# A Mamba block on eight cores: the last twelve own scan steps in two halves, not the last eight, with a ring of twelve decays

## The chip, the cores and the metric

The kernel runs on the eight cores of one Trainium2 chip (trn2), each with its own share of the work and no exchange between them. The metric is the device time in microseconds of the slowest core. A core has TensorE (PE in the profile; PEld is its weight load), VectorE (DVE), ScalarE (ACT), GpSimd (POOL) and SyncE (SP, which here issues all DMAs). Each runs its own list of instructions in order and waits on semaphores for the others.

## The reference

Input x is 4 sequences of 1024 positions with 512 channels. A layer norm and a selective scan with 16 states per channel are added to x, then a feed-forward network with ternary weights and quantised activations:

```python
def _selective_scan(u, delta, A, Bm, Cm):
    deltaA = jnp.exp(delta[..., None] * A[None, None])
    deltaB_u = delta[..., None] * Bm[:, :, None, :] * u[..., None]
    def step(h, inp):
        dA, dBu, c = inp
        h = dA * h + dBu
        y = jnp.einsum('bdn,bn->bd', h, c)
        return (h, y)
    ...
x = x + _L0_attn_ref(_layernorm(x), ...)       # y + u * D_param
x = x + _L0_ffn_ref(_layernorm(x), w_fc, w_proj)

def bitlinear(x, w):          # twice in the FFN, with an exact gelu between
    xn = layer_norm(x)
    x_hat = absmax_quant(xn); w_hat = ternarize_weights(w)
    return jnp.einsum('bsd,od->bso', x_hat, w_hat)
```

## The kernel before

A core computes 512 positions (half of a sequence), its "own" part; the 512 positions ahead of them, the "lead", are run through only to get the state with which the own part begins (hst). Channels lie on partitions in ND = 4 groups of 128, positions along the free axis (CH = 512). With NS = 16 states there are STEPS = 64 own steps: step s is state n = s // 4 of channel group a = s % 4, over all 512 positions.

An own step passes through four engines. ScalarE makes the decay exp(delta * A) into a slot of the ring da (own decays: line 665; in the diff `decay`). TensorE makes the fill, delta * B * u, in a PSUM bank, either from a diagonal matrix (`by_diagonal`, line 956, states 3, 6, 9, 12) or by transposing what ScalarE scaled by B (`by_transpose`, line 964, from `scale_b`, line 685). VectorE scans decay and fill into a slot of hh (`scan`, line 1342). GpSimd multiplies by C into a slot of pp (`product`, line 543; a few are done by VectorE at line 1327), and TensorE transposes that product and sums it in y (`gather`, line 986).

The last SPLIT = 8 steps are scanned in two halves of 256 positions: first the first halves of all eight, then the second halves. The list `runs` holds this: 56 whole runs, 8 first halves, 8 second halves, RUNS = 72. SECOND = 64 is the number of the first second half. When all gathers up to run 63 are done, positions 0 to 255 of y are complete, and the feed-forward part of position tiles 0 and 1 begins while the second halves run: `add_x(0)`, `centre_x(0)`, `measure_x(0)`, `quantise_x(0)`, `transpose_x(0)`, `hi_x(0)`, `low_x(0)` (line 1400), and then the matmuls z(0, 0) (line 1073). ScalarE copies the state at position 255 from hh into hst for each first half ("carried", line 784).

What sets the order is the program text of each engine:

- TensorE, for run r: the fill of run r, then the gather of run r - BEHIND, with BEHIND = 3. From run 70 on the gather comes first. There are four fill banks; from SECOND on only the two of aux. z(0, 0) stands behind the gather of run RUNS - 3.
- VectorE, for run r: the scan, and then the product of run r - 1 if that is one of its own (PROD_BY_DVE: 6, 14, ..., 54, and 61, 63, 71). After run 66 the steps of tile 0 stand between the scans.
- ScalarE: all 64 decays, with the scaling by B for the next state between them; then two passes over weight pieces (`magnitudes_second`, line 760, pieces 6 and 7) among the copies into hst, and the load of the gelu table.

The rings give the waits. A scan needs hh free, that is, the product of run r - 4. The decay of own step s waits for the scan of step s - DA, with DA = 8. A first half from the fifth on waits for the copy of the half four earlier:

```python
if SECOND - SPLIT + 4 <= r < SECOND:
    dve.wait_ge(carried, r - 4 - (SECOND - SPLIT) + 1)
```

and the copies and passes on ScalarE stand thus, with ABS_AT_CARRY = {6: 0, 7: 3}:

```python
for j in range(SPLIT):
    for k in ABS_AT_CARRY:
        if j == ABS_AT_CARRY[k]:
            magnitudes_second(k)
    r = SECOND - SPLIT + j
    act.wait_ge(step_done, STEPS + r + 1)
```

Of the kernel before, what the change touches and what calls it, by code (L numbers as in the profile page):

```python
# [6 lines left out]
ACT = mybir.ActivationFunctionType  # L7
# [19 lines left out]
def build(nc, x_own, x_lead, wx_t, wdt_t, b_dt, a_log, d_param, w_pieces, out):  # L27
# [5 lines left out]
    ND = D // P  # L33
    NT = CH // P
    STEPS = NS * ND
# [5 lines left out]
    LEAD, OWN = 0, 1  # L41
# [31 lines left out]
    OWN_SCALED = [n for n in range(NS) if n not in OWN_DIAG]  # L73


    SPLIT = 2 * ND
    HALF_CH = CH // 2
    runs = [(s, 0, CH) for s in range(STEPS - SPLIT)]
    runs += [(s, lo, lo + HALF_CH) for lo in (0, HALF_CH) for s in range(STEPS - SPLIT, STEPS)]
# [6 lines left out]
    EARLY, LOW = 3, 2  # L86

    BS = 3
    DA = 8
    FILLS = 4  # L90
    LEAD_FILLS = 3

# [30 lines left out]
    with ExitStack() as ctx:  # L123
# [16 lines left out]
        neg_a = sb("neg_a", [P, ND, NS])  # L140
# [19 lines left out]
        ut = sb("ut", [P, 2, ND, CH])  # L160
# [13 lines left out]
        rs = sb("rs", [P, 2, NT])  # L174

        da = w[:, ND:WP, :].rearrange("p k f -> p (k f)").bitcast(F32).rearrange("p (r t) -> p r t", r=DA)

        ln_out = [pp[:, :, :].rearrange("p r t -> p (r t)"), work[OWN]]

# [214 lines left out]
        with nc.Block() as block:  # L394
# [193 lines left out]
            def _(act):  # L588
# [72 lines left out]
                def decay(g, a, n, source):  # L661
                    if g >= DA:

                        act.wait_ge(step_done, g - DA + 1)
                    nc.scalar.activation(da[:, g % DA], source, ACT.Exp, scale=neg_a[:, a, n:n + 1]).then_inc(exp_ready, 1)  # L665

                def decay_direct(k, a, n):

                    if k == 0:
                        act.wait_ge(z_ready, ND)  # L670
                    else:
                        act.wait_ge(step_done, step_of_direct[k - 1] + 1)
                    nc.scalar.activation(da_direct, dsum[:, a, 0:CH], ACT.Exp, scale=neg_a[:, a, n:n + 1]).then_inc(exp_ready, 1)  # L673
# [81 lines left out]
                def magnitudes_second(k):  # L755

                    act.wait_ge(raw_in[k], 16)
                    if k > CG:
                        act.wait_ge(abs_second, k - CG)
                    nc.scalar.activation(ut[:, LEAD].rearrange("p a t -> p (a t)"), raw[k], ACT.Abs,  # L760
                                         accum_out=wsum[:, k + 1:k + 2]).then_inc(abs_second, 1)

                for t in range(NT):
# [1 line left out]
                for s in range(STEPS):  # L765
                    n, a = divmod(s, ND)
                    if s < ND:
                        act.wait_ge(delta_ready, ND + a // 2 + 1)
                    decay(STEPS + s, a, n, delta[:, OWN, a])
                    if n + 1 in OWN_SCALED:  # L770
                        scale_b(OWN_SCALED.index(n + 1), a)
                    for k in ABS_AT_STEP:
                        if s == ABS_AT_STEP[k]:
                            magnitudes_second(k)
# [392 lines left out]
            def _(dve):  # L1167
# [162 lines left out]
                def scan(r):  # L1330
                    s, lo, hi = runs[r]
                    dve.wait_ge(exp_ready, STEPS + s + 1)
                    dve.wait_ge(fill_done, fill_of_own[r] + 1)
                    if r >= 4:

                        dve.wait_ge(*prod_of[r - 4])

                    if SECOND - SPLIT + 4 <= r < SECOND:
                        dve.wait_ge(carried, r - 4 - (SECOND - SPLIT) + 1)
                    if r >= SECOND:  # L1340
                        dve.wait_ge(carried, r - SECOND + 1)
                    nc.vector.tensor_tensor_scan(hh[:, r % 4, lo:hi], da[:, (STEPS + s) % DA, lo:hi],  # L1342
                                                 fill[bank_of(fill_of_own[r])][:, lo:hi], hst[:, s:s + 1],
                                                 ALU.mult, ALU.add).then_inc(step_done, 1)
                    if r - 1 in PROD_BY_DVE:
                        product(r - 1)
# [156 lines left out]
```

## Time and profile before

| what | value |
|---|---|
| time, median of 3 runs | 254.1 us (254.09 to 254.11) |
| the profiled execution's own time | 253.99 us |
| its span on the slowest core (core 5) | 252.2 us |
| spans of the eight cores | 249.4 to 252.2 us |
| TensorE busy | 227.1 us (90%) |
| VectorE busy | 210.8 us (84%) |
| ScalarE busy | 197.8 us (78%) |
| GpSimd busy | 144.7 us (57%) |

The shares are means over stages with different limits. From about 97 us to 185 us the own steps run, with VectorE, TensorE and GpSimd all nearly full; from 185 us on it is the feed-forward part, with TensorE full. DMAs move 17.47 MB, mostly in the first 110 us.

### The profile page before, as it was taken

What the parts mean: (1) busy time and instruction counts of PE and PEld (TensorE: products, weight loads), DVE (VectorE), ACT (ScalarE), POOL (GpSimd) and SP (SyncE); (2) the same over time, 40 slices, a digit from 0 to 9 for tenths busy, and PEclk for the clock granted to TensorE, in tenths of its full rate; (3) what the DMA queues carried; (4) which work ended last, traced back from release to release, by engine and by line L of the source; (5) the groups of instructions that cost most, each with busy time, mean ns of one, the idle gap of its engine ahead of it and who ended that gap; (6) DMA issues with size and microseconds to landing.
All of it is one profiled execution on the core that took longest, in us unless ns stands there. A gap on an engine that the chain in (4) does not pass through costs nothing.

```text
span 252.2 us, 4545 instructions; the slowest of 8 cores (249.4 to 252.2 us)
## 1 busy us (share of the span) xinstructions
PE 227.1 (90%) x1574; PEld 178.9 (71%) x1574; DVE 210.8 (84%) x360; ACT 197.8 (78%) x337; POOL 144.7 (57%) x159
## 2 busy tenths in 40 slices
PE   5879569999897996989999998988989999999995
PEld 5747468778886995879898786966854455555574
DVE  3569946699999999899999999999986499899431
ACT  2349996889996699999998989988549879875430
POOL 3013796895673653989989899888576300031010
PEclk9999968999999999799999999999999999999999
DMA  7998700002207347930000000000000000001101
GB/s 166 253 319 276 213 1 3 1 5 71 97 1 208 127 165 229 298 143 3 3 3 0 0 3 0 3 0 0 4 1 0 4 0 0 0 3 39 45 32 54
DMA packets 4672, 17.47 MB, mean 69 GB/s; under 512 B 1237, under 2 KB 1493, under 8 KB 2986
## 3 DMA queue, kind: packets, MB, share of 16 engines
q1 hardware_dynamic: 4650, 17.18, 22.1%
q8 instruction: 13, 0.21, 0.4%
q14 instruction: 9, 0.07, 0.1%
HBM read 16.09 MB, written 1.09 MB: 68 GB/s over the span
## 4 chain that ended last, share of the span: by engine, by line
PE 36%; POOL 17%; issue 4%; DVE 3%; POOLq 0%; DVEq 0%
POOL pp L543 16%; PE y L1073 11%; PE aux L1121 10%; PE y L986 5%; DVE hh L1342 2%; PE y L1104 2%; PE dbu L956 2%; PE dbu L1121 1%; PE aux L964 1%; PE dbu L301 1%; PE aux L956 1%; POOL dg L491 1%; PE dbu L1095 1%; PE dbu L1104 1%; PE dbu L964 1%
## 5 line engine op out<-in xcount | busy, mean ns | idle before, releaser
L543 POOL TENSOR_TENSOR pp<-hh,cb 128x512 f32<-128x512 f32 (+1 forms) x62 | 73.4, 1211 | 15.8 <-DVE hh L1342 13.8
L986 PE MATMUL y<-ident,pp 128*128 128x128 f32 x256 | 42.7, 286 | 6.7 <-POOL pp L543 3.7
L665 ACT ACTIVATE w<-delta,neg_a 128x512 f32<-128x512 f32 x64 | 44.2, 710 | 3.3 <-DVE hh L1342 3.3
L1342 DVE TENSOR_TENSOR_SCAN hh<-w,hst,aux 128x512 f32<-128x512 f32 (+1 forms) x40 | 42.9, 1101 | 2.2 <-ACT w L665 0.8
L986 PEld LDWEIGHTS y<-ident,pp 128*128 128x128 f32 x256 | 28.7, 143 | 15.6 <-POOL pp L543 11.2
L1342 DVE TENSOR_TENSOR_SCAN hh<-w,hst,dbu 128x512 f32<-128x512 f32 (+1 forms) x32 | 37.0, 1193 | 0.4 <-issue 0.3
L956 PE MATMUL dbu<-bs,dut 128*128 128x128 f32 x256 | 34.0, 286 | 1.7 <-DVE w L1316 1.2
L956 PEld LDWEIGHTS dbu<-bs,dut 128*128 128x128 f32 x256 | 32.2, 201 | 3.8 <-issue 3.3
L685 ACT ACTIVATE bs<-dut,bt 128x512 f32<-128x512 f32 x48 | 33.7, 709 | 0.0
L665 ACT ACTIVATE w<-dsum,neg_a 128x512 f32<-128x512 f32 x48 | 31.6, 710 | 0.9 <-DVE dsum L1228 0.9
L1073 PE MATMUL y<-w,delta 128*128 128x512 f16 x128 | 28.9, 379 | 0.4 <-DVE delta L1400 0.4
L1121 PE MATMUL aux<-w,cb 128*128 128x512 f16 (+1 forms) x128 | 26.8, 352 | 0.0
L1316 DVE SCALAR_TENSOR_TENSOR w<-w,dbu 128x512 f32<-128x512 f32 x32 | 21.1, 679 | 3.1 <-PE dbu L956 3.1
L577 POOL TENSOR_SCALAR tiny<-tiny 128x1 f32<-128x1 f32 x4 | 0.8, 190 | 38.6 <-ACT bs L809 38.6
L505 POOL TENSOR_TENSOR pp<-work_lead,hh 128x512 f32<-128x512 f32 x16 | 20.8, 1308 | 3.4 <-DVE pp L1313 3.4
L1073 PEld LDWEIGHTS y<-w,delta 128*128 128x128 f16 x128 | 12.5, 98 | 13.9 <-issue 0.6
L956 PE MATMUL aux<-bs,dut 128*128 128x128 f32 x128 | 18.3, 288 | 3.5 <-DVE w L1316 2.0
L956 PEld LDWEIGHTS aux<-bs,dut 128*128 128x128 f32 x128 | 16.4, 200 | 5.0 <-issue 3.3
L1121 PEld LDWEIGHTS aux<-w,cb 128*128 128x128 f16 x128 | 12.4, 98 | 9.2 <-issue 0.2
L964 PE MATMUL aux<-ident,bs 128*128 128x128 f32 x104 | 16.9, 278 | 0.7 <-DVE hh L1342 0.6
L491 POOL TENSOR_TENSOR bs<-ident,bt 128x512 f32<-128x512 f32 x12 | 14.5, 1220 | 3.2 <-ACT bt L623 3.2
L673 ACT ACTIVATE aux<-dsum,neg_a 128x512 f32<-128x512 f32 x16 | 11.0, 685 | 5.5 <-DVE pp L1313 5.2
(177 smaller groups left out, 439.0 us busy)
## 6 DMA issues: line engine op xcount, KB each, us to landing
cb<-in_w_pieces SPq DMA_DIRECT2D x4, 1024.0 KB, 10.0
cb<-c_dram SPq DMA_DIRECT2D x4, 1024.0 KB, 5.6
xl<-in_x_lead SPq DMA_DIRECT2D x4, 256.0 KB, 4.0
xo<-in_x_own SPq DMA_DIRECT2D x2, 512.0 KB, 9.0
hh<-b_dram SPq DMA_DIRECT2D x1, 1024.0 KB, 6.8
work_lead<-in_w_pieces SPq DMA_DIRECT2D x1, 1024.0 KB, 7.1
dsum<-in_w_pieces SPq DMA_DIRECT2D x1, 1024.0 KB, 9.7
xl<-in_w_pieces SPq DMA_DIRECT2D x1, 1024.0 KB, 13.4
```

What stands on the lines that cost most here:

```text
L491: nc.gpsimd.tensor_tensor(lead_dg[:, j] if c == LEAD else dg[:, j % 2], ident[:, :].unsqueeze(1).to_broadcast([P, NT, P]), bt[:, c, :, n:n ...
L505: nc.gpsimd.tensor_tensor(pp[:, k % 4], work[LEAD][:, a * CH:(a + 1) * CH], b_wide[:, n - DIRECT[0]], ALU.mult).then_inc(direct_done, 1)
L543: nc.gpsimd.tensor_tensor(pp[:, r % 4, lo:hi], hh[:, r % 4, lo:hi], cb[:, n // per, n % per * CH + lo:n % per * CH + hi], ALU.mult).then_i ...
L665: nc.scalar.activation(da[:, g % DA], source, ACT.Exp, scale=neg_a[:, a, n:n + 1]).then_inc(exp_ready, 1)
L685: nc.scalar.activation(bs[:, m % BS, t * D:(t + 1) * D], dut[:, OWN, t], ACT.Copy, scale=bt[:, OWN, t, n:n + 1]).then_inc(bs_ready, 1)
L956: i = nc.tensor.matmul(fill[bank_of(f)][:, t * P:(t + 1) * P], dut[:, c, t, a * P:(a + 1) * P], lead_dg[:, j, t] if c == LEAD else dg[:, j ...
L964: i = nc.tensor.transpose(fill[bank_of(f)][:, t * P:(t + 1) * P], bs[:, m % BS, t * D + a * P:t * D + (a + 1) * P], ident[:, :])
L986: i = nc.tensor.matmul(y[:, t, a * P:(a + 1) * P], pp[:, r % 4, t * P:(t + 1) * P], ident[:, :], is_transpose=True, start=(s == 0), stop=( ...
L1073: m = nc.tensor.matmul(zb[:, k], part[:, i, a * P:(a + 1) * P], w1[:, a, k * 512:(k + 1) * 512], start=(v == 0 and a == 0), stop=(v == 1 a ...
L1121: m = nc.tensor.matmul(acc[:, cols], part[:, i % 2, q * P:(q + 1) * P], w2[:, q, cols], start=(k == 0 and v == 0 and a == 0), stop=(k == H ...
L1316: nc.vector.scalar_tensor_tensor(da[:, i % DA], da[:, i % DA], 1.0, fill[bank_of(k)], ALU.mult, ALU.mult, accum_out=hst[:, s:s + 1]).then_ ...
L1342: nc.vector.tensor_tensor_scan(hh[:, r % 4, lo:hi], da[:, (STEPS + s) % DA, lo:hi], fill[bank_of(fill_of_own[r])][:, lo:hi], hst[:, s:s + ...
```

## The change

SPLIT becomes 12, so that `runs` holds 52 whole runs, 12 first halves and 12 second halves, RUNS = 76; SECOND stays 64. The products that VectorE takes become 6, 14, ..., 46, and 61, 63, 75: the one of run 54 goes to GpSimd. Since the decays of all split steps are read twice, the ring of own decays needs twelve slots: eight stay where da was, four are new, in the lead's half of ut, which nobody reads after the lead's du is made. The decay of own step s then waits for the scan of step s - 12 (`own_decay`). ScalarE's passes over the weight pieces used that half of ut for their unused output; it goes to the lead's half of delta. The code that follows SPLIT, RUNS and SECOND moves along: z(0, 0) stands behind the gather of run 73, and ScalarE makes twelve copies into hst.

```diff
--- before.py
+++ after.py
@@ -73,7 +73,7 @@
     OWN_SCALED = [n for n in range(NS) if n not in OWN_DIAG]
 
 
-    SPLIT = 2 * ND
+    SPLIT = 3 * ND
     HALF_CH = CH // 2
     runs = [(s, 0, CH) for s in range(STEPS - SPLIT)]
     runs += [(s, lo, lo + HALF_CH) for lo in (0, HALF_CH) for s in range(STEPS - SPLIT, STEPS)]
@@ -86,7 +86,7 @@
     EARLY, LOW = 3, 2
 
     BS = 3
-    DA = 8
+    DA, OWN_DA = 8, 12
     FILLS = 4
     LEAD_FILLS = 3
 
@@ -174,6 +174,7 @@
         rs = sb("rs", [P, 2, NT])
 
         da = w[:, ND:WP, :].rearrange("p k f -> p (k f)").bitcast(F32).rearrange("p (r t) -> p r t", r=DA)
+        own_da = [da[:, r] for r in range(DA)] + [ut[:, LEAD, r] for r in range(OWN_DA - DA)]
 
         ln_out = [pp[:, :, :].rearrange("p r t -> p (r t)"), work[OWN]]
 
@@ -664,6 +665,16 @@
                         act.wait_ge(step_done, g - DA + 1)
                     nc.scalar.activation(da[:, g % DA], source, ACT.Exp, scale=neg_a[:, a, n:n + 1]).then_inc(exp_ready, 1)
 
+                def own_decay(s, a, n):
+                    if s < DA:
+                        act.wait_ge(step_done, STEPS - DA + s + 1)
+                    elif s < OWN_DA:
+
+                        act.wait_ge(du_ready, ND)
+                    else:
+                        act.wait_ge(step_done, STEPS + s - OWN_DA + 1)
+                    nc.scalar.activation(own_da[s % OWN_DA], delta[:, OWN, a], ACT.Exp, scale=neg_a[:, a, n:n + 1]).then_inc(exp_ready, 1)
+
                 def decay_direct(k, a, n):
 
                     if k == 0:
@@ -757,7 +768,7 @@
                     act.wait_ge(raw_in[k], 16)
                     if k > CG:
                         act.wait_ge(abs_second, k - CG)
-                    nc.scalar.activation(ut[:, LEAD].rearrange("p a t -> p (a t)"), raw[k], ACT.Abs,
+                    nc.scalar.activation(delta[:, LEAD].rearrange("p a t -> p (a t)"), raw[k], ACT.Abs,
                                          accum_out=wsum[:, k + 1:k + 2]).then_inc(abs_second, 1)
 
                 for t in range(NT):
@@ -766,7 +777,7 @@
                     n, a = divmod(s, ND)
                     if s < ND:
                         act.wait_ge(delta_ready, ND + a // 2 + 1)
-                    decay(STEPS + s, a, n, delta[:, OWN, a])
+                    own_decay(s, a, n)
                     if n + 1 in OWN_SCALED:
                         scale_b(OWN_SCALED.index(n + 1), a)
                     for k in ABS_AT_STEP:
@@ -1339,7 +1350,7 @@
                         dve.wait_ge(carried, r - 4 - (SECOND - SPLIT) + 1)
                     if r >= SECOND:
                         dve.wait_ge(carried, r - SECOND + 1)
-                    nc.vector.tensor_tensor_scan(hh[:, r % 4, lo:hi], da[:, (STEPS + s) % DA, lo:hi],
+                    nc.vector.tensor_tensor_scan(hh[:, r % 4, lo:hi], own_da[s % OWN_DA][:, lo:hi],
                                                  fill[bank_of(fill_of_own[r])][:, lo:hi], hst[:, s:s + 1],
                                                  ALU.mult, ALU.add).then_inc(step_done, 1)
                     if r - 1 in PROD_BY_DVE:
```

On VectorE, where whole scans give way to halves, this stood (512 wide is a whole run, 256 a half; L1342 is a scan, L1327 a product; hh is the state, w and ut hold the decays, dbu and aux the fills). The first row is the product of run 46:

```order
L1327 TENSOR_TENSOR pp<-hh,cb 128x512
L1342 SCALAR_TENSOR_TENSOR hh<-w,hst,dbu 128x512 x2
L1342 SCALAR_TENSOR_TENSOR hh<-w,hst,aux 128x512 x2
L1342 SCALAR_TENSOR_TENSOR hh<-w,hst,dbu 128x512 x2
L1342 SCALAR_TENSOR_TENSOR hh<-w,hst,aux 128x512 x2
L1327 TENSOR_TENSOR pp<-hh,cb 128x512
L1342 SCALAR_TENSOR_TENSOR hh<-w,hst,dbu 128x256 x2
L1342 SCALAR_TENSOR_TENSOR hh<-w,hst,aux 128x256 x2
```

and now, from the same product on (the lines are numbered 11 higher):

```order
L1338 TENSOR_TENSOR pp<-hh,cb 128x512
L1353 SCALAR_TENSOR_TENSOR hh<-w,hst,dbu 128x512 x2
L1353 SCALAR_TENSOR_TENSOR hh<-w,hst,aux 128x512 x2
L1353 SCALAR_TENSOR_TENSOR hh<-w,hst,dbu 128x256 x2
L1353 SCALAR_TENSOR_TENSOR hh<-w,hst,aux 128x256 x2
L1353 SCALAR_TENSOR_TENSOR hh<-ut,hst,dbu 128x256 x2
L1353 SCALAR_TENSOR_TENSOR hh<-ut,hst,aux 128x256 x2
```

Runs 52 to 55 have become halves, the product of run 54 is gone from VectorE, and runs 56 to 59 read the new slots in ut.

On ScalarE, the end of the decays and the copies into hst (L665 a decay, L685 the scaling by B, L760 a pass over a weight piece, L784 a copy) before:

```order
L685 ACTIVATE bs<-dut,bt 128x512
L665 ACTIVATE w<-delta,neg_a 128x512 x4
L760 ACTIVATE ut,wsum<-xl 128x2048
L784 ACTIVATE hst<-hh 128x1 x3
L760 ACTIVATE ut,wsum<-spare 128x2048
L784 ACTIVATE hst<-hh 128x1 x5
L785 ACT_TABLE_LOAD
```

and now:

```order
L696 ACTIVATE bs<-dut,bt 128x512
L676 ACTIVATE w<-delta,neg_a 128x512 x4
L771 ACTIVATE delta,wsum<-xl 128x2048
L795 ACTIVATE hst<-hh 128x1 x3
L771 ACTIVATE delta,wsum<-spare 128x2048
L795 ACTIVATE hst<-hh 128x1 x9
L796 ACT_TABLE_LOAD
```

The row is the same but for the nine copies; the first of them is now that of run 52, not 56.

On VectorE, at the end of the second halves (L1400 is low_x(0), L1368 the start of measure_x(1)), before:

```order
L1342 SCALAR_TENSOR_TENSOR hh<-w,hst,aux 128x256 x2
L1400 SCALAR_TENSOR_TENSOR delta<-dbu,delta 128x512
L1342 SCALAR_TENSOR_TENSOR hh<-w,hst,aux 128x256
L1327 TENSOR_TENSOR pp<-hh,cb 128x256
L1368 TENSOR_REDUCE tiny<-dut 128x1
```

and now:

```order
L1353 SCALAR_TENSOR_TENSOR hh<-ut,hst,aux 128x256 x2
L1411 SCALAR_TENSOR_TENSOR delta<-dbu,delta 128x512
L1353 SCALAR_TENSOR_TENSOR hh<-ut,hst,aux 128x256
L1353 SCALAR_TENSOR_TENSOR hh<-w,hst,aux 128x256 x4
L1338 TENSOR_TENSOR pp<-hh,cb 128x256
L1379 TENSOR_REDUCE tiny<-dut 128x1
```

Behind low_x(0) stand five scans in place of one.

## Rows read from the trace of the kernel before

**Rows 1.** Chain that ended last, near the start of z(0,0): start, us, what

```profile
184.03 0.68 DVE delta L1400
...
184.95 1.89 PE y L1073 x8
```

**Rows 2.** Stretches: start:end, length, busy us and instructions of each engine

```profile
97.35:170.22 72.87, 66.62 (x533) 59.27 (x532) 70.85 (x64) 69.55 (x111) 66.70 (x53) 0.98 0.17 52
...
184.95:249.56 64.61, 64.56 (x370) 37.59 (x370) 45.94 (x81) 41.79 (x83) 13.98 (x40) 1.00 0.04 13
```

**Rows 3.** Timeline of VectorE: start, us, engine, line, operation, tiles, count, idle before

```profile
164.95 2.42 DVE L1342 TENSOR_TENSOR_SCAN hh<-w,hst,dbu 128x512 f32<-128x512 f32 x2
...
169.63 0.66 DVE L1327 TENSOR_TENSOR pp<-hh,cb 128x512 f32<-128x512 f32 x1
170.22 1.38 DVE L1342 TENSOR_TENSOR_SCAN hh<-w,hst,dbu 128x256 f32<-128x256 f32 x2
171.51 0.72 DVE L1342 TENSOR_TENSOR_SCAN hh<-w,hst,aux 128x256 f32<-128x256 f32 x1
172.46 0.75 DVE L1342 TENSOR_TENSOR_SCAN hh<-w,hst,aux 128x256 f32<-128x256 f32 x1 [0.23 <-issue]
...
175.04 0.40 DVE L1327 TENSOR_TENSOR pp<-hh,cb 128x256 f32<-128x256 f32 x1
175.36 1.38 DVE L1342 TENSOR_TENSOR_SCAN hh<-w,hst,aux 128x256 f32<-128x256 f32 x2
...
184.03 0.67 DVE L1400 SCALAR_TENSOR_TENSOR delta<-dbu,delta 128x512 f16<-128x512 f32 x1
184.61 0.74 DVE L1342 TENSOR_TENSOR_SCAN hh<-w,hst,aux 128x256 f32<-128x256 f32 x1
```

**Rows 4.** Timeline of TensorE: gathers (L986) and fills (L964) around the seam

```profile
166.70 0.66 PE L986 MATMUL y<-ident,pp 128*128 128x128 f32 x4
167.19 0.60 PE L964 MATMUL aux<-ident,bs 128*128 128x128 f32 x4
...
171.49 0.66 PE L986 MATMUL y<-ident,pp 128*128 128x128 f32 x4 [0.27 <-POOL pp L543]
171.99 0.38 PE L964 MATMUL aux<-ident,bs 128*128 128x128 f32 x2
...
184.10 0.44 PE L986 MATMUL y<-ident,pp 128*128 128x128 f32 x2 [0.31 <-POOL pp L543]
```

**Rows 5.** Timeline of GpSimd: products (L543), whole and half

```profile
159.82 1.65 POOL L543 TENSOR_TENSOR pp<-hh,cb 128x512 f32<-128x512 f32 x1 [0.73 <-DVE hh L1342]
...
162.89 3.76 POOL L543 TENSOR_TENSOR pp<-hh,cb 128x512 f32<-128x512 f32 x3
...
172.10 2.79 POOL L543 TENSOR_TENSOR pp<-hh,cb 128x256 f32<-128x256 f32 x4
...
175.20 0.83 POOL L543 TENSOR_TENSOR pp<-hh,cb 128x256 f32<-128x256 f32 x1 [0.32 <-DVE hh L1342]
```

**Rows 6.** ScalarE: one row of its waits (us, times, longest), then its timeline

```profile
ACT w L665 <- DVE hh L1342: 3.3, 7, 1.0
...
166.47 0.71 ACT L665 ACTIVATE w<-delta,neg_a 128x512 f32<-128x512 f32 x1
167.41 0.72 ACT L665 ACTIVATE w<-delta,neg_a 128x512 f32<-128x512 f32 x1 [0.23 <-DVE hh L1342]
168.58 0.72 ACT L665 ACTIVATE w<-delta,neg_a 128x512 f32<-128x512 f32 x1 [0.45 <-DVE hh L1342]
169.75 0.72 ACT L665 ACTIVATE w<-delta,neg_a 128x512 f32<-128x512 f32 x1 [0.45 <-DVE hh L1342]
170.38 1.90 ACT L760 ACTIVATE ut<-xl 128x2048 f32<-128x2048 f32 x1
...
172.27 0.37 ACT L784 ACTIVATE hst<-hh 128x1 f32<-128x1 f32 x3
172.55 1.90 ACT L760 ACTIVATE ut<-spare 128x2048 f32<-128x2048 f32 x1
```

## The prediction, made before the changed kernel was timed

> **What bounds the kernel now.** I read the chain of waits first, from its end. It closes on one long stretch of TensorE: the first matmul group of the feed-forward part, which I call z(0,0), starts at 184.95 us, and what released it is VectorE's low_x(0) at 184.03 [rows 1]. The table of stretches says what follows: from 184.95 to 249.56 TensorE is busy 64.56 of 64.61 us, so there whatever shifts z(0,0) shifts the end by as much [rows 2]. The same table says what precedes it: from 97.35 to 170.22 VectorE is busy 70.85 of 72.87 us with the own scans [rows 2]. So I then read VectorE's own timeline from 165 us to 185 us [rows 3], and beside it TensorE, GpSimd and ScalarE at the place where whole scans give way to halves [rows 4 to 6]. The question is one number: when z(0,0) starts in the changed kernel.
>
> I number the runs as the code does: run r is one scan, 52 to 63 end with the first halves, 64 and up are second halves. Run 52 starts at 164.95 [rows 3], and no order or wait that VectorE meets ahead of it is changed: up to here the two kernels agree. The times below are those of the profiled execution (253.99 us with its span of 252.2 us and what lies around it; the median of the three runs is 0.11 above).
>
> **The change, part by part.**
>
> *VectorE's work.* Four whole scans go. One costs 1.17 us from start to start, (169.63 - 164.95) / 4 [rows 3]: 4.68 us. The whole product of run 54 moves off VectorE: 170.22 - 169.63 = 0.59 us [rows 3]. Eight half scans come at (171.51 - 170.22) / 2 = 0.645 us each [rows 3]: 5.16 us. VectorE's work changes by -4.68 - 0.59 + 5.16 = -0.11 us: nothing is saved, since each split scan costs 2 x 0.645 - 1.17 = 0.12 us more than a whole one. The Trainium skill, page "VectorE: DVE Perf Modes", section "The TRN2 errata — SBUF-src ops pay a fixed extra latency per instruction", speaks against such splitting: it puts 58 cycles on an SBUF source and 120 on a PSUM source, at 0.96 GHz an estimate of 0.06 to 0.125 us a split. The row has 0.12, so four splits are nearer 0.48 than 0.24 us; by the low end the sum would be 0.24 us lower.
>
> *The seam, first wait.* Run 55 can't start before TensorE has made its fill, and on TensorE that fill stands behind the gather of run 51, which waits for GpSimd's product 51. GpSimd ends the products 49 to 51 at 162.89 + 3.76 = 166.65 [rows 5]; the gather follows at 166.70 and the fill behind it starts at 167.19 [rows 4]. Both are where they were. As a half fill it takes 0.38 (as the one at 171.99), and the scan follows 0.09 later (171.99 + 0.38, then 172.46) [rows 3, 4]: run 55 at 167.66. Before, whole scans covered this (run 55 was due only at 168.46). Now VectorE would be ready for it after three halves, at 164.95 + 3 x 0.645 = 166.89. A wait of 0.77 us takes the place of the 0.23 that the old seam has at 172.46 [rows 3].
>
> *The seam, second wait.* Run 56 needs a free slot of hh, and the code makes it wait until ScalarE has carried run 52's state out. On ScalarE that copy stands behind all 64 decays and a pass over 2048 columns (the magnitudes of piece 6). The ring of twelve lets ScalarE run ahead: it loses its waits for scans, 3.3 us in seven [rows 6]. Three of them, 0.23 + 0.45 + 0.45 = 1.13, lie ahead of the last three decays; the other 2.2 come earlier. So the decay of step 60, at 166.47 before, comes at 164.3; four decays at 0.615 end at 166.75; the pass takes 172.27 - 170.38 = 1.89 and the copy some 0.2 with its signal [rows 6]: carried at 168.85. Run 56 would have been ready at 167.66 + 0.645 = 168.31 and starts at 168.9: 0.58 more. Run 59 waits in the same way for the carry of run 55, behind the second pass (piece 7). That pass starts 172.55 - 172.27 = 0.28 after the first carry [rows 6], so carry 55 is done at 168.65 + 0.28 + 1.89 + 0.2 = 171.05, where VectorE is due at 168.9 + 3 x 0.645 = 170.83: 0.23 more. No scan waited for a decay before (the fills set the few waits), so the ring gives VectorE nothing back.
>
> *Start of the second halves.* Run 64 is thus at 164.95 + 12 x 0.645 + 0.32 (product 61) + 0.77 + 0.58 + 0.23 = 174.59. Before it started at 175.36 + 0.645 = 176.00 [rows 3], so it is 1.41 us earlier.
>
> *From there to z(0,0).* Before, 184.95 - 176.00 = 8.95 us. Up to low_x(0) the same instructions stand on VectorE in the same order, and run 71 starts 184.61 - 176.00 = 8.61 after run 64 [rows 3]; this holds in both. But z(0,0) stands on TensorE behind all gathers save the last two: behind that of run 69 before, behind that of run 73 now. Low_x(0), which released it, is then long done. Runs 71 to 73 go at some 0.68 us each, between the 0.645 of VectorE and the 0.70 of GpSimd's halves (2.79 for four) [rows 5], and two banks only are left for their fills. So: 8.61 + 2 x 0.68, then scan 73 itself 0.72, 0.1 to GpSimd, product 0.72, 0.04 to TensorE, and the gather 0.3 (between the 0.25 after which a next instruction starts and its whole 0.44 at 184.10 [rows 4]): 11.85 us. That is 2.90 us more.
>
> *GpSimd* gets run 54 back, as two halves: between runs 46 and 61 it has no product taken off it. In the first halves it makes 0.70 us against 0.645, 0.05 us a run, but the waits above let it catch up, so I take nothing; without them it would be 9 x 0.05 = 0.5 us. Beside a VectorE product one of GpSimd's takes 1.65 instead of 1.28 (159.82 [rows 5]), or 0.83 as a half. The Trainium skill, "SBUF — State Buffer", section "Who interferes with whom", says that a VectorE instruction with two SBUF inputs contends with a GpSimd one that reads SBUF. A scan has one data input in SBUF, its decay, and the other in PSUM, in either ring; by that rule nothing is slowed beside scans, and the 1.25 pitch of products 49 to 51 agrees. *Costs nothing:* the dump of the magnitudes into delta (written by the same pass, read by nobody), the wait of decays 8 to 11 on du (done long before 97 us). SyncE and its DMAs wait for nothing that moves; no DMA is added.
>
> **Sum.** -1.41 + 2.90 = +1.49 us at z(0,0), and the stretch behind it follows rigidly: 253.99 + 1.49 = 255.5 us. GpSimd's scale for the first gelu starts only after product 74, some 0.5 us later still; TensorE first needs that gelu's bank in the fifth matmul group, z(1,0), so I take this as hidden.
>
> **The rivals.**
> *Only the first wait counts.* If ScalarE is further ahead than worked out, the carries come in time: then 0.77 is left of the 1.58 us of waits, and +0.68: 254.7 us. For it: ScalarE's gain is a sum of small waits. Against it: it would have to be 0.6 us more.
> *Not slower.* If the seam cost nothing, VectorE would set the pace as before: run 64 at 173.01, z(0,0) at 184.86, 0.1 us earlier, and with runs 71 to 73 at 0.645 another 0.1: 253.8 us. The point from which it decides: fill 55 ready by 166.8 in place of 167.57, so product 51 by 165.9, where scan 51 itself ends only at about 165.0 (run 52 starts at 164.95) and GpSimd needs 1.25. Against it stand the rows; a gain beyond 0.2% has no mechanism that I see in them.
> *More lost.* If ScalarE's lead doesn't come, its decays end at 166.47 + 4 x 0.615 = 168.93 and both carries are 2.2 us later: 257.7 us. Half of that, or GpSimd's halves at 0.83 rather than 0.70, gives 256.5. For it: GpSimd's one half at 0.83 [rows 5]. Against it: the code lets decay s go at scan s - 12.
> The change doing nothing at all is excluded: the order on the engines differs from run 52 on.
>
> **How the numbers follow.** About 0.2% (0.5 us) is what a measurement of this kernel can tell from no change: slower begins at 254.6, faster below 253.6. Forecast (255.0 to 256.0) 0.55; first wait only (254.4 to 255.0) 0.20, of which 0.13 is above 254.6; not slower 0.12, of which 0.04 beyond the bound; more lost 0.13. Slower 0.81, same 0.15, faster 0.04. The range takes in the first rival's price with its lower edge and half of the last: 254.3 to 256.5.
>
> **What would show it.** In the changed profile: VectorE idle by about 0.8 us ahead of run 55, released by TensorE's fill; idle ahead of runs 56 and 59, released by ScalarE's copies into hst; ScalarE's waits for scans at or near none; run 64 at about 174.6; z(0,0) released by a gather (GpSimd's product), not by low_x(0), near 186.4; behind it TensorE full as before. It is wrong if run 64 starts by 173.1 or earlier, if z(0,0) follows run 64 by clearly less than 11.8 us, or if TensorE shows new gaps behind z(0,0).

## The result: 256.45 us, and the trace of the changed kernel

The changed kernel takes 256.45 us (median of 4 runs, 256.23 to 256.71), the kernel before 254.09 beside it: a ratio of 1.0093, with a 95% interval of 1.0079 to 1.0107. It is slower by 2.4 us where 1.4 were forecast (255.5). Timed again with the later experiments it took 256.03 us, a ratio of 1.0082 [1.0069, 1.0094]. The range of 254.3 to 256.5 holds both; the forecast's own band of 255.0 to 256.0 holds neither. In a few runs the cores of one die showed a lower granted clock and the time was some per cent longer (268.79 and 278.78 us in one experiment, 266.04 in another, 277.45 once in the kernel before); all medians and ratios here are of the other runs.

The profiled execution took 256.38 us, its span is the first line of the page:

```profile
span 254.2 us, 4577 instructions; the slowest of 8 cores (251.4 to 254.2 us)
```

The chain that ended last (start, us, what), where [rows 1] stood before:

```profile
185.86 0.44 PE y L997 x2
186.30 1.73 PE y L1084 x8
...
215.20 0.34 issue
215.54 0.63 PE dbu L1115 x4
```

Z(0,0) is now released by a gather (L997), no longer by VectorE's low_x(0), as forecast. New is the second pair: 29 us later the chain has a wait ahead of the transposes of h (L1115; h is what the gelus make). The table of stretches (columns as in [rows 2]), from run 52 to z(0,0) and from there to the last VectorE instruction:

```profile
164.81:186.13 21.32, 18.38 (x128) 13.40 (x127) 19.68 (x36) 12.12 (x29) 16.16 (x23) 1.00 0.01 2
186.13:251.49 65.36, 64.93 (x372) 37.49 (x370) 45.97 (x81) 41.98 (x83) 14.70 (x41) 1.00 0.04 13
```

The first stretch was 184.95 - 164.95 = 20.00 us before, the second 64.61 [rows 2]. So 1.32 us are lost ahead of z(0,0) and 0.75 behind it, where TensorE was taken to be full. By steps, all from the two profiled executions:

| | before | after | difference | forecast |
|---|---|---|---|---|
| run 52 starts | 164.95 | 164.81 | -0.14 | 0 |
| run 52 to run 64 | 11.05 | 9.45 | -1.60 | -1.41 |
| run 64 to z(0,0) | 8.95 | 11.87 | +2.92 | +2.90 |
| z(0,0) to the last VectorE instruction | 64.61 | 65.36 | +0.75 | 0 |
| to the end of the span | 2.64 | 2.71 | +0.07 | 0 |
| outside the span | 1.79 | 2.18 | +0.39 | 0 |
| **sum** | 253.99 | 256.38 | **+2.39** | +1.49 |

VectorE's timeline around the seam, which answers to [rows 3], and two rows from behind z(0,0):

```profile
164.81 1.36 DVE L1353 TENSOR_TENSOR_SCAN hh<-w,hst,dbu 128x256 f32<-128x256 f32 x2
166.29 0.75 DVE L1353 TENSOR_TENSOR_SCAN hh<-w,hst,aux 128x256 f32<-128x256 f32 x1
167.53 0.75 DVE L1353 TENSOR_TENSOR_SCAN hh<-w,hst,aux 128x256 f32<-128x256 f32 x1 [0.49 <-PE aux L975]
168.54 1.39 DVE L1353 TENSOR_TENSOR_SCAN hh<-ut,hst,dbu 128x256 f32<-128x256 f32 x2 [0.27 <-ACT hst L795]
...
170.72 0.75 DVE L1353 TENSOR_TENSOR_SCAN hh<-ut,hst,aux 128x256 f32<-128x256 f32 x1
...
173.61 1.38 DVE L1353 TENSOR_TENSOR_SCAN hh<-w,hst,aux 128x256 f32<-128x256 f32 x2
...
200.88 0.69 DVE L1411 SCALAR_TENSOR_TENSOR delta<-dbu,delta 128x512 f16<-128x512 f32 x1 [3.46 <-ACT delta L839]
...
214.75 1.28 DVE L1411 SCALAR_TENSOR_TENSOR cb<-dbu,cb 128x512 f16<-128x512 f32 x2
```

Run 55 waits for TensorE's fill, run 56 for ScalarE's copy into hst. The row at 173.61 holds runs 63 and 64; run 64 is its second, at 173.61 + 0.645 = 174.26. The row at 200.88 is low_x(2), which stood at 198.93 before (with a wait of 3.45). The last row holds the low parts of h's first two pieces, at 212.80 before; VectorE has no idle time between these two rows, in either kernel.

On TensorE the fill of run 55 (L975) is behind the gather of run 51, as in [rows 4]. The last two rows are where TensorE loses time that was not forecast: the 24 matmuls at 197.98 took 5.34 us before, and the transposes ran at 213.64, with no wait:

```profile
166.56 0.66 PE L997 MATMUL y<-ident,pp 128*128 128x128 f32 x4 [0.37 <-POOL pp L544]
167.05 0.38 PE L975 MATMUL aux<-ident,bs 128*128 128x128 f32 x2
...
197.98 5.55 PE L1084 MATMUL y<-w,delta 128*128 128x512 f16 x24
...
215.54 0.63 PE L1115 MATMUL dbu<-ident,bs 128*128 128x128 f32 x4 [0.34 <-issue]
```

GpSimd's last product (run 74; run 70 before), and the first and last instruction of its scale for the first gelu (rows of GpSimd's timeline, as in [rows 5]):

```profile
186.03 0.72 POOL L544 TENSOR_TENSOR pp<-hh,cb 128x256 f32<-128x256 f32 x1 [0.23 <-DVE hh L1353]
186.85 0.36 POOL L565 TENSOR_SCALAR tiny<-tiny 128x1 f32<-128x1 f32 x1
...
189.86 0.19 POOL L572 TENSOR_TENSOR tiny<-tiny,gam 128x1 f32<-128x1 f32 x1
```

In the kernel before the two rows of the scale were:

```profile
185.00 0.19 POOL L564 TENSOR_SCALAR tiny<-tiny 128x1 f32<-128x1 f32 x1
...
187.94 0.19 POOL L571 TENSOR_TENSOR tiny<-tiny,gam 128x1 f32<-128x1 f32 x1
```

ScalarE's timeline, where [rows 6] stood; the last three rows are the first gelu, hi_x(1) and hi_x(2):

```profile
163.87 2.55 ACT L676 ACTIVATE w<-delta,neg_a 128x512 f32<-128x512 f32 x4
166.33 1.90 ACT L771 ACTIVATE delta<-xl 128x2048 f32<-128x2048 f32 x1
...
168.23 0.37 ACT L795 ACTIVATE hst<-hh 128x1 f32<-128x1 f32 x3
168.51 1.90 ACT L771 ACTIVATE delta<-spare 128x2048 f32<-128x2048 f32 x1
...
190.09 0.69 ACT L802 ACTIVATE cb<-y,tiny 128x512 f32<-128x512 f32 x1 [7.32 <-POOL tiny L572]
...
192.47 0.58 ACT L839 ACTIVATE delta<-dbu 128x512 f16<-128x512 f32 x1
...
200.26 0.59 ACT L839 ACTIVATE delta<-dbu 128x512 f16<-128x512 f32 x1
```

And that same gelu in the kernel before:

```profile
188.16 0.69 ACT L791 ACTIVATE cb<-y,tiny 128x512 f32<-128x512 f32 x1 [3.65 <-POOL tiny L571]
```

The four decays run without a wait now; over the own scans (97.35 to 170.22) the groups of L676 show 0.0 us of idle time, where 3.3 us in seven stood in [rows 6]. What took the place of that is at the bottom: ScalarE works its list in order, the first gelu stands at the list's head, and it waits 7.32 us for GpSimd's scale.

**Theory after this reading.** The 0.75 us comes from GpSimd's scale. It starts behind GpSimd's last product, and it ends 190.05 - 186.13 = 3.92 us after z(0,0) starts, 188.13 - 184.95 = 3.18 before. The first gelu follows it. From that gelu to hi_x(2) ScalarE works without a break, 10.17 us (10.15 before); low_x(2) on VectorE waits for hi_x(2), and VectorE works without a break from there to the low part of h's first piece. TensorE meets this chain twice: z(2,0), the last eight of the 24 matmuls at 197.98, waits for low_x(2) (0.21 us), and by the program text the transposes at 215.54 wait for the PSUM bank that the low part at 214.75 reads (0.51 more, start to start). The rival: the 0.75 comes from something else in the changed kernel (the ring in ut, the dump into delta, contention), and the gelu waits where nothing needs it.

### The profile page after: what moved, and what is told of

Same layout as the page of the kernel before. It is cut to its first block, busy times and chain, and to the rows that moved or that the text cites. A ratio compares the mean times of both kernels' runs of the same rounds, so it can differ in the third digit from the quotient of the medians.

```text
span 254.2 us, 4577 instructions; the slowest of 8 cores (251.4 to 254.2 us)
## 1 busy us (share of the span) xinstructions
PE 228.2 (90%) x1574; PEld 178.5 (70%) x1574; DVE 211.3 (83%) x363; ACT 198.3 (78%) x341; POOL 146.3 (58%) x164
## 4 chain that ended last, share of the span: by engine, by line
PE 32%; POOL 20%; issue 6%; DVE 2%; POOLq 0%; DVEq 0%
POOL pp L544 19%; PE y L1084 11%; PE aux L1132 10%; PE y L997 3%; DVE hh L1353 2%; PE y L1115 2%; PE dbu L967 2%; PE dbu L1132 1%; PE aux L967 1%; POOL dg L492 1%; PE dbu L1115 1%; PE dbu L1106 1%; PE y L984 0%; PE dbu L975 0%; DVE xo L1423 0%
## 5 line engine op out<-in xcount | busy, mean ns | idle before, releaser
L544 POOL TENSOR_TENSOR pp<-hh,cb 128x512 f32<-128x512 f32 (+1 forms) x67 | 75.0, 1147 | 16.1 <-DVE hh L1353 14.4
L997 PE MATMUL y<-ident,pp 128*128 128x128 f32 x256 | 43.6, 287 | 7.0 <-POOL pp L544 4.4
L997 PEld LDWEIGHTS y<-ident,pp 128*128 128x128 f32 x256 | 28.9, 144 | 16.7 <-POOL pp L544 13.1
L1353 DVE TENSOR_TENSOR_SCAN hh<-w,hst,aux 128x512 f32<-128x512 f32 (+1 forms) x30 | 30.9, 1055 | 2.0 <-PE aux L967 1.1
L676 ACT ACTIVATE w<-delta,neg_a 128x512 f32<-128x512 f32 x44 | 30.9, 709 | 0.0
L1353 DVE TENSOR_TENSOR_SCAN hh<-w,hst,dbu 128x512 f32<-128x512 f32 (+1 forms) x22 | 24.8, 1167 | 0.7 <-PE dbu L975 0.4
L1327 DVE SCALAR_TENSOR_TENSOR w<-w,dbu 128x512 f32<-128x512 f32 x32 | 21.1, 681 | 2.8 <-PE dbu L967 2.7
L975 PE MATMUL aux<-ident,bs 128*128 128x128 f32 x108 | 17.8, 275 | 0.8 <-DVE hh L1353 0.6
## 6 DMA issues: line engine op xcount, KB each, us to landing
xl<-in_x_lead SPq DMA_DIRECT2D x4, 256.0 KB, 4.4
```

Source lines behind the costliest of these rows:

```text
L544: nc.gpsimd.tensor_tensor(pp[:, r % 4, lo:hi], hh[:, r % 4, lo:hi], cb[:, n // per, n % per * CH + lo:n % per * CH + hi], ALU.mult).then_i ...
L676: nc.scalar.activation(own_da[s % OWN_DA], delta[:, OWN, a], ACT.Exp, scale=neg_a[:, a, n:n + 1]).then_inc(exp_ready, 1)
L975: i = nc.tensor.transpose(fill[bank_of(f)][:, t * P:(t + 1) * P], bs[:, m % BS, t * D + a * P:t * D + (a + 1) * P], ident[:, :])
L997: i = nc.tensor.matmul(y[:, t, a * P:(a + 1) * P], pp[:, r % 4, t * P:(t + 1) * P], ident[:, :], is_transpose=True, start=(s == 0), stop=( ...
L1327: nc.vector.scalar_tensor_tensor(da[:, i % DA], da[:, i % DA], 1.0, fill[bank_of(k)], ALU.mult, ALU.mult, accum_out=hst[:, s:s + 1]).then_ ...
L1353: nc.vector.tensor_tensor_scan(hh[:, r % 4, lo:hi], own_da[s % OWN_DA][:, lo:hi], fill[bank_of(fill_of_own[r])][:, lo:hi], hst[:, s:s + 1] ...
```

## The experiments

Each diff is against the changed kernel unless it says otherwise. "Ratio" is against the kernel before, run beside it, with its 95% interval.

**The ring alone.** The decays keep their twelve slots and the magnitudes go into delta, but only the last eight steps are split.

```diff
-    SPLIT = 3 * ND
+    SPLIT = 2 * ND
```

> One part alone: the ring of twelve decays and the moved dump of the magnitudes, with SPLIT left at 8. My theory: no scan waited for a decay, so VectorE gains nothing and the new slots cost nothing; ScalarE's waits for scans (3.3 us in seven) go to about zero, and the time stays at 254.1 us, within 0.3. Rival: reading decays from the lead's half of ut, or a ScalarE that runs ahead, costs or gives something by itself: then 254.1 plus or minus at least 0.5, and part of the 2.4 us of the change comes from the ring.

Measured: 253.9 us, ratio 1.0 [0.9985, 1.0016]. One row of ScalarE's waits (us, times, longest):

```profile
ACT hst L795 <- DVE hh L1353: 4.8, 5, 2.7
```

ScalarE's waits with the decays are gone, it waits 4.8 us with the copies instead, and VectorE gains nothing. The ring and the dump are free and worthless by themselves; the loss comes only with the number of split steps.

**Ten split steps.**

```diff
-    SPLIT = 3 * ND
+    SPLIT = 10
```

> The changed kernel with ten split steps in place of twelve (54 whole runs, 10 and 10 halves; the ring stays at twelve). My theory: the end of the second halves, the z(0,0) behind it and GpSimd's scale move with the number of halves behind low_x(0): three scans there, not five, and a seam that costs nearly as much. z(0,0) 0.4 to 0.7 us later than before, GpSimd's scale about 1 us later, 254.8 to 255.1 us: about half of the loss. Rival: the loss is the seam's alone, whatever its place: 255.8 to 256.2 us, as with twelve.

Measured: 254.98 us, ratio 1.0037 [1.0023, 1.0052], a little under half of the loss (1.0082 to 1.0093 with twelve) for half of the added steps. Z(0,0) starts 20.54 us after run 52, where it was 20.00 before and is 21.32 with twelve. The table of stretches, behind z(0,0):

```profile
185.14:250.23 65.09, 64.75 (x372) 37.54 (x369) 45.81 (x81) 41.91 (x83) 14.53 (x41) 1.00 0.04 13
```

The stretch is 0.48 longer than before, so this loss grows with the split too.

**The scale repeated, in the kernel before.** This tests the theory where nothing of the change is present: the first five of the scale's small instructions run twice for tile 0 (the second time for nothing).

```diff
+                    for again in range(2 if i == 0 else 1):
-                    link(nc.gpsimd.tensor_scalar(r, squares_sum, 1.0 / D, LN_EPS, ALU.mult, ALU.add))
+                        link(nc.gpsimd.tensor_scalar(r, squares_sum, 1.0 / D, LN_EPS, ALU.mult, ALU.add))
...
```

> The kernel BEFORE, with the first five of GpSimd's seven small operations for tile 0's scale done twice: 2.5 us more between its last product and the first gelu, and nothing else. z(0,0) isn't touched. My theory: the chain from this scale over ScalarE's gelus and VectorE to TensorE's transposes of h has no slack in the kernel before, so that the end moves by nearly all of it: gaps of 2.2 to 2.5 us in TensorE's last stretch, 256.2 to 256.5 us. Rival, as my prediction had it: the gelu has room until z(1,0), 8 us after z(0,0), and the delay is hidden: 254.0 to 254.3 us.

Measured: 256.06 us, ratio 1.0077 [1.0063, 1.009]: 2.0 us more than the 254.03 beside it, a little less than expected. The table of stretches of this kernel, behind z(0,0):

```profile
184.98:251.83 66.85, 65.10 (x370) 37.40 (x370) 45.88 (x81) 41.79 (x83) 15.88 (x45) 1.00 0.04 13
```

ScalarE's timeline, the first gelu:

```profile
190.45 0.69 ACT L792 ACTIVATE cb<-y,tiny 128x512 f32<-128x512 f32 x1 [5.91 <-POOL tiny L572]
```

TensorE's timeline, its waits for low_x(1), for low_x(2) and at the transposes of h:

```profile
194.19 3.63 PE L1074 MATMUL y<-w,delta 128*128 128x512 f16 x16 [1.10 <-DVE delta L1401]
...
201.97 1.90 PE L1074 MATMUL y<-w,delta 128*128 128x512 f16 x8 [0.26 <-DVE delta L1401]
...
215.88 0.63 PE L1105 MATMUL dbu<-ident,bs 128*128 128x128 f32 x4 [0.34 <-issue]
```

Z(0,0) starts where it did (184.98), the gelu 2.3 us later, and the stretch is 2.24 us longer. The theory stands: a later scale is paid for in full, and nothing of the change is needed for it. Here it is so late that low_x(1) holds up TensorE too.

**The scale early.** On GpSimd, tile 0's scale goes in among the second halves' products.

```diff
+                    if r == SECOND + EARLY + 1:
+                        scale_x(0)
...
-                for i in range(TILES):
+                for i in range(1, TILES):
                     scale_x(i)
```

> The changed kernel with GpSimd's scale of tile 0 (seven small operations, 3.2 us) moved from behind its last product to behind the product of run 68, where it was idle for 2.2 us. My theory of the part that I missed: the first gelu came 2 us later than before because this scale starts behind the last product; through ScalarE, and VectorE's work on the first tile of h, that opened 0.7 us of gaps in TensorE's last stretch. Then the stretch from z(0,0) to the end shrinks from 65.4 to 64.6 us, while z(0,0) comes up to 0.25 later (products 69 to 73 wait for the scale): 256.0 us. Rival, the gaps have another cause (VectorE's rounding of weights alone, or TensorE's clock): the stretch stays at 65.4 and the time is 256.4 to 256.7.

Measured: 255.91 us, ratio 1.0079 [1.006, 1.0097], hardly less than the changed kernel's second timing (256.03). The table of stretches, behind z(0,0):

```profile
186.59:251.21 64.62, 64.56 (x371) 37.65 (x370) 46.09 (x82) 42.20 (x83) 12.02 (x34) 1.00 0.04 13
```

ScalarE's timeline, the first gelu:

```profile
188.57 0.69 ACT L803 ACTIVATE cb<-y,tiny 128x512 f32<-128x512 f32 x1 [5.80 <-PE y L1085]
```

TensorE's timeline, a gather among the last ones, and the transposes of h:

```profile
183.18 0.44 PE L998 MATMUL y<-ident,pp 128*128 128x128 f32 x2 [1.13 <-POOL pp L544]
...
215.28 0.60 PE L1116 MATMUL dbu<-ident,bs 128*128 128x128 f32 x4
```

The gelu now waits for z(0,0) itself, the wait at h is gone and the stretch is 64.62, that of before to 0.01 us. But the scale's 3 us now stand among the products: TensorE waits 1.13 us for one, and z(0,0) comes 12.33 us after run 64 instead of 11.87. So of the 0.74 us regained behind z(0,0), 0.46 is lost ahead of it.

The kernels that leave the order of z alone then line up, all from their profiled executions:

| | first gelu after z(0,0) | z(0,0) to the last instruction |
|---|---|---|
| scale early | 1.98 | 64.62 |
| before | 3.21 | 64.61 |
| ring alone | 3.21 | 64.62 |
| ten split steps | 3.71 | 65.09 |
| later passes (below) | 3.86 | 65.25 |
| changed, timed again | 3.94 | 65.31 |
| seam free; one product back (both below) | 3.95 | 65.32 |
| changed | 3.96 | 65.36 |
| before, scale repeated | 5.47 | 66.85 |

Up to 3.21 us a later gelu costs nothing, beyond it 2.26 us cost 2.24. The kernel before stood at the corner.

**The magnitudes' passes later.** This takes away the second wait at the seam: the two passes over 2048 columns go ahead of the carries (the copies into hst) of runs 55 and 60 in place of 52 and 55.

```diff
-    ABS_AT_CARRY = {6: 0, 7: 3}
+    ABS_AT_CARRY = {6: 3, 7: 8}
```

> The changed kernel with ScalarE's two passes over weight pieces moved behind the copies that runs 56 to 59 wait for (piece 6 behind the third copy, piece 7 behind the eighth). My theory: VectorE's waits for ScalarE's copies (0.27 ahead of run 56, some 0.16 ahead of run 59) are gone, run 64 and z(0,0) come 0.4 us earlier, and so does GpSimd's last product: 256.0 us against 256.45. Rival, the waits are absorbed behind run 64, where TensorE and GpSimd set the pace: 256.4.

Measured: 255.66 us, ratio 1.0078 [1.0054, 1.0102]. VectorE's timeline, from run 56 and from run 60:

```profile
168.12 1.36 DVE L1353 TENSOR_TENSOR_SCAN hh<-ut,hst,dbu 128x256 f32<-128x256 f32 x2
...
170.69 1.43 DVE L1353 TENSOR_TENSOR_SCAN hh<-w,hst,dbu 128x256 f32<-128x256 f32 x2
```

No row waits for ScalarE any more. Run 64 is 8.94 us after run 52 (9.45 in the changed kernel's first profile, 9.20 in its second), and the ratio can't be told from the changed kernel's 1.0082 [1.0069, 1.0094].

**The seam free.** With the later passes, and on TensorE the gather of run 51 moved behind the fill of run 55, which ends the first wait.

```diff
                     make_fill(r)
+                    if r == STEPS - SPLIT + 3:
+                        gather(r - BEHIND - 1)
-                    if r >= BEHIND:
+                    if r >= BEHIND and r != STEPS - SPLIT + 2:
                         gather(r - BEHIND)
```

> As e2_passes_later, and on TensorE the gather of run 51 stands behind the fill of run 55, which thus no longer waits for GpSimd's whole product 51. My theory: the wait ahead of run 55 (0.49 us, and 0.14 ahead of run 54 which stays) goes too; run 64 starts at about 173.5 us in place of 174.26, z(0,0) and the last product 0.7 to 0.8 us earlier: 255.7 us. Rival, GpSimd sets the pace of the first halves (0.70 us a product against 0.645 a scan): the wait comes back at run 57 or later, and the time is that of e2_passes_later.

Measured: 255.77 us, ratio 1.0088 [1.0064, 1.0113]. VectorE's timeline, from runs 54, 56 and 63:

```profile
166.19 1.38 DVE L1355 TENSOR_TENSOR_SCAN hh<-w,hst,aux 128x256 f32<-128x256 f32 x2
167.90 1.44 DVE L1355 TENSOR_TENSOR_SCAN hh<-ut,hst,dbu 128x256 f32<-128x256 f32 x2 [0.32 <-PE dbu L975]
...
173.00 1.38 DVE L1355 TENSOR_TENSOR_SCAN hh<-w,hst,aux 128x256 f32<-128x256 f32 x2
```

Run 55 no longer waits; run 56 does, 0.32 us, for its fill. Run 56 starts 167.90 - 164.72 = 3.18 us after run 52, 0.18 sooner than with the later passes alone (168.12 - 164.76), and run 64 comes no sooner: 8.93 us after run 52 against 8.94. From run 56 to run 63 it is 5.10 us, less the VectorE product of 0.32 some 0.68 a run: nearer to the 0.70 of GpSimd's halves [rows 5] than to VectorE's 0.645. What was gained at the seam went into that pace.

**One half product back to VectorE.** With the seam free, run 56's product goes to VectorE, so that GpSimd has one less.

```diff
-    PROD_BY_DVE = ... + [SECOND - 3, SECOND - 1, RUNS - 1]
+    PROD_BY_DVE = ... + [STEPS - SPLIT + 4, SECOND - 3, SECOND - 1, RUNS - 1]
```

> As e4_seam_free, with the half product of run 56 done by VectorE (0.32 us) in place of GpSimd (0.70 us). e4 left run 64 where e2 had it (173.65 against 173.70 us), so GpSimd's chain of half products is the suspect for the rest of the seam. If it is, run 64 comes 0.3 to 0.4 us earlier (173.3) and the time falls by as much against e4: 255.4 us. Rival: VectorE's own work decides there, and the added 0.32 us shows: run 64 at 173.9 or later and 256.0 us.

Measured: 255.53 us, ratio 1.0063 [1.0047, 1.008]. VectorE's timeline, from runs 56 and 63:

```profile
168.08 1.44 DVE L1355 TENSOR_TENSOR_SCAN hh<-ut,hst,dbu 128x256 f32<-128x256 f32 x2 [0.31 <-PE dbu L975]
...
173.28 1.38 DVE L1355 TENSOR_TENSOR_SCAN hh<-w,hst,aux 128x256 f32<-128x256 f32 x2
```

With two VectorE products of 0.32 among them, the seven runs take (5.20 - 0.64) / 7 = 0.65 each: relieved, GpSimd holds nobody up, which shows that the 0.68 was its pace. But VectorE spends the 0.32 itself, and run 64 is 9.02 us after run 52, no better. The median is 0.24 lower than with the seam free, but the spans agree (medians 253.65 and 253.6 us); the difference lies outside the span (last section).

**Z(0,0) spread among the last fills.** The eight matmuls of z(0,0) go two by two behind the last four fills, and z(0,1) around the last gathers, so that z waits for no gather.

```diff
                     make_fill(r)
+                    q = r - (RUNS - 4)
+                    if q >= 0:
+                        z_part(0, 2 * q, 2 * q + 2)
...
-                z(0, 0)
+                z_part(1, 0, 4)
...
-                z(0, 1)
+                z_part(1, 4, 8)
```

> The changed kernel with the eight matmuls of z(0,0) set in pairs between the gathers and fills of the last four runs, and half of z(0,1) ahead of the last two gathers. It measures the step that put z(0,0) behind the gather of run 73. If TensorE alone bounded the last stretch, z(0,2) would come 1.3 us earlier (189.5 against 190.8) and so would the end: 255.1 us. My theory after the runs so far: the first gelu still waits for GpSimd's scale, behind its last product at about 190 us, and VectorE's work on h holds TensorE from 215 us on as in the changed kernel; TensorE's gain is given back there: 256.2 to 256.5 us.

Measured: 256.08 us, ratio 1.0083 [1.007, 1.0095]. TensorE's timeline:

```profile
193.60 3.63 PE L1098 MATMUL y<-w,delta 128*128 128x512 f16 x16 [0.60 <-DVE delta L1428]
...
201.37 1.90 PE L1098 MATMUL y<-w,delta 128*128 128x512 f16 x8 [0.26 <-DVE delta L1428]
...
215.28 0.63 PE L1129 MATMUL dbu<-ident,bs 128*128 128x128 f32 x4 [0.33 <-issue]
```

TensorE does its first groups in time that it had idle, and gives it all back in three waits (0.60 + 0.26 + 0.33 us) for low parts and at the transposes of h, for the gelu starts at 189.86 as late as ever. TensorE's late z(0,0) alone is thus not what the 2.4 us are: with its delay taken away the gelu's is left, and that is no smaller.

**All of it together**: later passes, free seam, early scale, z spread.

> All four edits together: ScalarE's passes later, run 51's gather behind the fill of run 55, GpSimd's scale of tile 0 behind the product of run 68, z(0,0) among the last gathers. My theory (both the place of z(0,0) and the start of GpSimd's scale must move for a gain): z(0,2) at about 189.0 us against 189.6 in the kernel before, the stretch behind it full: 253.5 us, 0.5 below the kernel before. Rival: VectorE's chain of low parts, rounding and quantising sets the last stretch, whatever TensorE does: 255 us or more.

Measured: 254.73 us, ratio 1.004 [1.0026, 1.0055], better than the change by 1.3 us and still slower than before. On TensorE's timeline z(0,2) starts in time, and the wait at the transposes of h is there again:

```profile
189.00 7.08 PE L1101 MATMUL y<-w,delta 128*128 128x512 f16 x32
...
213.73 0.63 PE L1132 MATMUL dbu<-ident,bs 128*128 128x128 f32 x4 [0.34 <-issue]
```

I put it down to add_x(2) on VectorE, which stands behind the last scans and the last product (the product ends 22.46 us after run 52 starts, 20.92 before), and through which hi_x(1) on ScalarE comes late; the next kernel tests that.

**The additions first.** As the last, with add_x(2) and add_x(3) ahead of measure_x(1) on VectorE, z(0,2) ahead of transpose_x(1) on TensorE, and gelu(0,1) ahead of hi_x(1) on ScalarE. VectorE's part of the diff:

```diff
                 product(RUNS - 1)
-                measure_x(1)
-                quantise_x(1)
                 add_x(2)
                 add_x(3)
+                measure_x(1)
+                quantise_x(1)
```

> As e6_all, and the feed-forward head put in another order: VectorE adds tiles 2 and 3 to x directly behind the last product (before it measures tile 1), TensorE does z(0,2) ahead of the transposes of tile 1, ScalarE does gelu(0,1) ahead of hi_x(1). In e6 z(0,2) waited for add_x(2) at 189.0 us and ScalarE's gelus were as late as before. My theory: z(0,2) at about 188.4, the gelus of tile 0 done 1.4 us earlier, no gap at 213 us: 253.4 us, 0.6 below the kernel before. Rival: low_x(1) and what follows on VectorE keep their times, and the end stays at that of e6: 254.7 us.

Measured: 254.76 us, ratio 1.0022 [1.0004, 1.0039]; the wait at the transposes of h is gone, the gain expected did not come. Add_x(2) on VectorE's timeline:

```profile
188.17 0.69 DVE L1393 SCALAR_TENSOR_TENSOR xo<-y,xo 128x512 f32<-128x512 f32 x1 [0.63 <-PE y L998]
```

TensorE's timeline:

```profile
188.97 1.89 PE L1101 MATMUL y<-w,delta 128*128 128x512 f16 x8
191.04 0.66 PE L1123 MATMUL dbu<-ident,dut 128*128 128x128 f32 x4 [0.18 <-DVE dut L1407]
```

The addition waits for the last gathers, which wait for the last products. Z(0,2) itself starts sooner now (23.95 us after run 52, 24.50 before), but the quantising of tile 1 stands behind the additions, and the transposes of tile 1 wait for it. From run 52 to the last VectorE instruction it is 0.39 us more than before (85.00 against 84.61), and another 0.39 lies outside the span (2.18 against 1.79; last section). So what is left inside hangs on the end of the recurrence, which is later with twelve split steps, and no order tried here hid that. No version that was run beats the kernel before.

## Why the prediction came out as it did

*What the change removes and adds: held.* Half scans start 0.645 us apart, as taken; VectorE's work stayed nearly what it was (211.3 us busy, 210.8 before). The Trainium skill, "VectorE: DVE Perf Modes", section "The TRN2 errata — SBUF-src ops pay a fixed extra latency per instruction", gave an estimate of 0.06 to 0.125 us a split; the trace has 0.12 again, the upper end. By the Trainium skill's "SBUF — State Buffer", section "Who interferes with whom", a scan with one data input in SBUF doesn't contend with GpSimd, wherever its decay lies; the ring alone measured 1.0, which agrees.

*The seam, first wait: right in size.* 0.77 us were worked out. Three halves would have brought VectorE to 164.81 + 1.94 = 166.75, run 55 started at 167.53: 0.78 (0.49 of it in the row's bracket, 0.19 already ahead of run 54). Little of it could be had back: with run 55's wait gone, GpSimd's pace takes what was gained. The prediction had priced that pace (0.5 us without the waits) but left it out of the rival "not slower". The rival "not slower" (run 64 at 173.01 if the seam cost nothing) falls with that: in no kernel with twelve split steps did run 64 come less than 8.93 us after run 52, against the 8.06 of VectorE's own work.

*The seam, second wait: a term mis-sized.* Run 56 lost 168.54 - 167.53 - 0.645 = 0.37 us, not 0.58; run 59 lost 0.25 against 0.23 (whose terms add to 171.02, not 171.05). ScalarE's first pass starts at 166.33, not 166.75. The ring's gain was read from the brackets, and a bracket holds less than the wait costs: 168.58 - 167.41 - 0.615 = 0.56 where it has 0.45 [rows 6]. The four earlier waits, 2.2 us in brackets, come to 2.55 from start to start in the trace of the kernel before. So run 64 is 9.45 us after run 52, not 9.64. "Only the first wait counts" is out, since 0.62 us of the other two were there. The price of "more lost" (256.5) was nearly reached, but by neither of its causes: ScalarE's lead came, and GpSimd's halves kept to some 0.7 us beside scans. That the wide range holds the result, by 0.05 us, is therefore luck.

*From run 64 to z(0,0): held.* 11.85 us worked out, 11.87 measured, and the release by a gather with it.

*The stretch behind z(0,0): the step that failed.* It said that the scale, "some 0.5 us later still", is hidden because TensorE first needs that gelu's bank in z(1,0). The delay is about right (0.74), the use is wrong: I asked who reads the gelu's bank, not what stands behind the gelu on ScalarE. There everything up to hi_x(2) waits in line, and low_x(2), the quantising of h and its low parts on VectorE depend on that. The prediction's own sign of being wrong, new gaps behind z(0,0), is there: 0.21 us at z(2,0) and 0.51 at the transposes of h. The full TensorE of [rows 2] hid a second chain of the same length; the change made that chain later than z(0,0) by 0.74, and 0.75 showed. The scale is later by more than z(0,0) because in the kernel before z(0,0) waited for low_x(0) until 184.95, 0.85 us behind the start of its last gather at 184.10 [rows 1, 4], while GpSimd went on; now it follows its gather by 186.13 - 185.86 = 0.27. That is 0.58 of the 0.74.

*"And what lies around it": not constant.* 0.39 us are lost outside the span; the prediction carried that time over unchanged. Its cause is open.

So the sum was 0.90 us short in the profiled execution: 0.75 by the hidden chain and 0.39 + 0.07 at and behind the end, less 0.19 at the seam and 0.14 ahead of run 52, with 0.02 more behind run 64. The direction came from the term that held: splitting four more scans moves run 64 up by 1.6 us and puts four more runs of 0.7 us between it and the gather that z(0,0) stands behind.

## What to carry to other kernels

A wait at the head of an in-order list is priced by everything queued behind it, not by who reads that instruction's own result. A stretch in which one engine is 99.9% busy may still have a second chain of the same length beside it: before a start is shifted, follow each chain that feeds the stretch and ask by how much it shifts against the others. And finer pieces help only as far as the slowest engine in the loop follows: here VectorE at 0.645 met GpSimd at 0.70 [rows 5], and the consumer at a fixed place behind the last pieces paid for their number.

## What was not expected of the hardware

The time outside the span goes by the program. Over all runs the medians are 1.78 to 1.82 us for the kernel before, the ring alone, the repeated scale and ten split steps, and 2.13 to 2.18 for all with twelve split steps (each kernel's runs within 0.13 us), save one: with run 56's product on VectorE it is 1.87. It doesn't go by GpSimd's instructions alone: the repeated scale has 164 of them on its page, as the changed kernel has, at 1.82. No run tells why.

ScalarE's copies kept their own time in a run in which VectorE was early: in the profile of the early scale run 52 started at 164.26, 0.55 before the changed kernel's, ScalarE's first pass at 166.30 against 166.33, and run 56 at the same 168.54, so that its wait grew from 0.27 to 0.82 us:

```profile
168.54 1.38 DVE L1354 TENSOR_TENSOR_SCAN hh<-ut,hst,dbu 128x256 f32<-128x256 f32 x2 [0.82 <-ACT hst L796]
```

So the earlier start was lost at the next copy.
